# A convolution moved to TensorE, late expert splits, turned blocks by VectorE and idle products in a two-layer kernel

### Which function is being tuned?

```python
# layer 0, attention part (x is the layer norm of the input)
gi = jnp.einsum('ntc,hc->nth', x, Wi)
gate, u = jnp.split(gi, 2, axis=-1)
u = jax.lax.conv_general_dilated(u.transpose(0, 2, 1), conv_w, window_strides=(1,), padding=[(K - 1, 0)], dimension_numbers=('NCH', 'OIH', 'NCH'), feature_group_count=HID) + conv_b[None, :, None]
u = u.transpose(0, 2, 1)
fg = jnp.einsum('nth,gh->ntg', u, Wg) + bg
forget, inp = jnp.split(fg, 2, axis=-1)
alpha = jnp.exp(-8.0 * jax.nn.softplus(forget_base) * jax.nn.sigmoid(forget))
beta = jnp.sqrt(1.0 - alpha ** 2 + 1e-06)
xt = beta * jax.nn.sigmoid(inp) * u
_, h = jax.lax.scan(step, ...)            # h = a * h + xx
return jnp.einsum('nth,ch->ntc', jax.nn.gelu(gate, approximate=False) * h, Wo)
# layer 0, dense mixture of 8 experts
g = jnp.einsum('bsh,ehf->ebsf', x, w_gate)
u = jnp.einsum('bsh,ehf->ebsf', x, w_up)
h = jax.nn.silu(g) * u
expert_out = jnp.einsum('ebsf,efh->ebsh', h, w_down)
out = jnp.einsum('ebsh,bse->bsh', expert_out, cw)     # cw: two softmaxes, multiplied and normalised
# layer 1, attention part: the delta rule, step by step
S = a * (S - b * (Sk[:, :, None] * k_t[:, None, :])) + b * (v_t[:, :, None] * k_t[:, None, :])
# layer 1, feed-forward part: soft mixture of 16 experts with 64 slots each
```

### What does the change do?

In the first block the convolution becomes four TensorE products for each half of the 192 channels: the projection's weights are multiplied by the taps on GpSimd beforehand, and the products read the padded, turned input at four offsets, adding up in one bank. The recurrence of a group is cut in halves (class `Recurrence`), and group G's last two forget/input products, its exponentials and its square roots move into the start of the mixture. Eighteen products on a constant tile come before the first transposes. In the mixture the weights of experts 4 to 7 (before: 6 and 7) are split by ScalarE and VectorE between the units, GpSimd's part for experts 2 and 3 comes at its start, and the side jobs stand at other units, some of them moved from VectorE to ScalarE. Behind the mixture 24 and 72 idle products stand around the last transposes. In the inversion, levels 0 to 3 leave out the products of the transpose; VectorE's 32x32 block transpose makes it from the matrix.

```diff
-LATE_EXPERTS = (E0 - 2, E0 - 1)
+LATE_EXPERTS = tuple(range(E0 // 2, E0))
...
+    def shift(self, act, nc, values, to, i):
+
+        act.wait_ge(self.inverse, i + 1)
+        for t in range(i * TPI, (i + 1) * TPI):
+            last = nc.scalar.activation(to[:, t * P:(t + 1) * P], values[:, t * P:(t + 1) * P], ACT.Identity, bias=self.mean[:, t:t + 1], scale=self.rstd[:, t:t + 1])
+        return last
...
+    def decay(self, act, nc, c, n):
+        act.wait_ge(self.fg_ps, 4 * self.g + n + 1)
+        nc.scalar.activation(self.gates(c), self.fg_bank[c][0:HC, :], ACT.Tanh, bias=self.hbg[:, c:c + 1], scale=0.5).then_inc(self.s["tanh"], 1)
+        if c < 2:
+            act.wait_ge(self.s["tanh"], n + 1)
+            nc.scalar.activation(self.half(self.al, c), self.gates(c), ACT.Exp, bias=self.rate[:, c:c + 1], scale=self.rate[:, c:c + 1]).then_inc(self.s["alpha"], 1)
+
+    def square_root(self, act, nc):
+        for c in range(2):
+            act.wait_ge(self.s["square"], c + 1)
+            nc.scalar.activation(self.half(self.h, c), self.half(self.h, c), ACT.Sqrt, bias=self.quarter, scale=-0.25).then_inc(self.s["beta_r"], 1)
+
+    def square(self, dve, nc, c):
+        dve.wait_ge(self.s["alpha"], c + 1)
+        nc.vector.tensor_tensor(self.half(self.h, c), self.half(self.al, c), self.half(self.al, c), ALU.mult).then_inc(self.s["square"], 1)
+
+    def gate_input(self, dve, nc, c):
+        dve.wait_ge(self.s["tanh"], c + 3)
+        nc.vector.scalar_tensor_tensor(self.half(self.be, c), self.half(self.be, c), 1.0, self.half(self.u, c), ALU.add, ALU.mult).then_inc(self.s["xt0"], 1)
+
+    def weigh_input(self, dve, nc, c):
+        dve.wait_ge(self.s["beta_r"], c + 1)
+        dve.wait_ge(self.s["xt0"], c + 1)
+        nc.vector.tensor_tensor(self.half(self.be, c), self.half(self.be, c), self.half(self.h, c), ALU.mult).then_inc(self.s["xt"], 1)
...
+        F.proj, G.proj = (banks[0], banks[3]), (banks[7], banks[4])
+        F.fg_bank, G.fg_bank = (banks[3], banks[0], banks[1], banks[2]), (banks[7], banks[6], banks[5], banks[1])
...
+                pool.wait_ge(wi_in, 16)
+                for c in range(2):
+                    pool.wait_ge(taps_in[c], 16)
+                    of_half = taps[:, c * TAPS * HC:(c + 1) * TAPS * HC].rearrange("p (k h) -> p k h", k=TAPS)
+                    p.tensor_tensor(of_half, of_half, wi[:, HID + c * HC:HID + (c + 1) * HC].unsqueeze(1).to_broadcast([P, TAPS, HC]), ALU.mult).then_inc(s["taps"], 1)
                 staging.low(pool, p, 0)
-                for e in range(1, LATE_EXPERTS[0]):
...
+                staging.low(pool, p, 1)
...
+                for c in range(4):
+                    F.decay(act, nc, c, c)
+                load_set(5, ACT.Sqrt)
+                act.wait_ge(s["quarter"], 1)
+                F.square_root(act, nc)
+                gelu(F)
+                gelu(G)
+                add_bias(G, 0)
+                load_set(6, ACT.Sqrt)
                 select(1)
-                act.wait_ge(s["padz"], 2)
-                act.wait_ge(first_loaded, 16 * len(first_loads))
-                for g, B in groups:
-                    act.wait_ge(s["proj_ps"], 2 * g + 1)
-                    for c in range(2):
-                        last = a.copy(B.up[:, c, :, TAPS - 1:], tile3(B.bank[(3, 0)[c]][0:HC, :], 2))
-                    last.then_inc(s["upad"], 1)
-                    act.wait_ge(s["upad"], g + 1)
-                    for c in range(2):
-                        a.activation(B.uq[:, c], B.up[:, c, :, 0:SEQ], ACT.Identity, bias=cb[:, c:c + 1], scale=cw[:, c * TAPS:c * TAPS + 1]).then_inc(s["tap"], 1)
-                    if g == 0:
-                        copy_turned(*groups[1])
-                    act.wait_ge(s["proj_ps"], 2 * g + 2)
-                    for c in range(2):
-                        last = a.activation(B.gg[:, c * STEP:(c + 1) * STEP], B.bank[1 + c][0:HC, :], ACT.Gelu)
-                    last.then_inc(s["gelu"], 1)
-
-                load_set(3, ACT.Exp)
-                act.wait_ge(s["spG"], 1)
-                for g, B in groups:
-                    for c in range(4):
-                        act.wait_ge(s["fg_ps"], 4 * g + c + 1)
-                        a.activation(B.gates(c), B.bank[FG_BANK[c]][0:HC, :], ACT.Tanh, bias=hbg[:, c:c + 1], scale=0.5).then_inc(s["tanh"], 1)
-                        if c < 2:
-                            act.wait_ge(s["tanh"], 4 * g + c + 1)
-                            a.activation(B.al[:, c * STEP:(c + 1) * STEP], B.gates(c), ACT.Exp, bias=sp[:, 10 + c:11 + c], scale=sp[:, 10 + c:11 + c]).then_inc(s["alpha"], 1)
-                    load_set(4 + g, ACT.Sqrt)
-                    act.wait_ge(s["quarter"], 1)
-                    act.wait_ge(s["beta"], g + 1)
-                    a.activation(B.h, B.h, ACT.Sqrt, bias=quarter[0:HC, :], scale=0.25).then_inc(s["beta_r"], 1)
+                select(2)
                 next_norm.square_root(act, nc, 0)
+                add_bias(G, 1)
+                load_set(7, ACT.Exp)
...
+                def convolve(B, c):
+                    pe.wait_ge(s["xT"], B.g + 1)
+                    pe.wait_ge(s["taps"], c + 1)
+                    for k in range(TAPS):
+                        last = mm(B.bank[1 + c][0:HC, :], taps[:, (c * TAPS + k) * HC:(c * TAPS + k + 1) * HC], B.xT[:, :, k:k + SEQ],
+                                  start=k == 0, stop=k == TAPS - 1)
+                    last.then_inc(s["u_ps"], 1)
...
+                pe.wait_ge(s["warm"], 1)
+                for _ in range(WARM):
+                    mm(banks[7][:, :], warm[:, 0:P], warm[:, :], start=True, stop=True)
...
+                turn(F)
+                convolve(F, 0)
+                convolve(F, 1)
+                turn(G)
                 pe.wait_ge(loaded, 16 * len(loads))
-                for g, B in groups:
-                    pe.wait_ge(s["u"], g + 1)
-                    pe.wait_ge(s["gelu"], g + 1)
-                    for c in range(4):
-                        for k in range(2):
-                            last = mm(B.bank[FG_BANK[c]][0:HC, :], wg[:, k * 2 * HID + c * HC:k * 2 * HID + (c + 1) * HC],
-                                      B.u[:, k * STEP:(k + 1) * STEP], start=k == 0, stop=k == 1)
-                        last.then_inc(s["fg_ps"], 1)
-                pe.wait_ge(s["y"], 1)
-                recurrence_out(nc, groups[0][1], wo).then_inc(s["out_ps"], 1)
+                pe.wait_ge(s["u"], 2)
+                for c in range(4):
+                    forget_input(nc, F, c)
+                pe.wait_ge(F.s["tanh"], 2)
+                project(F)
+                convolve(G, 0)
+                project(G)
+                pe.wait_ge(F.s["tanh"], 4)
+                recurrence_out(pe, nc, F, wo, F.bank[2]).then_inc(s["out_ps"], 1)
+                convolve(G, 1)
+                pe.wait_ge(s["u"], 4)
+                pe.wait_ge(s["gelu"], 4)
+                for c in range(2):
+                    forget_input(nc, G, c)
...
-                for g, B in groups:
-                    for k, (before, after) in enumerate((("tap", "tap1"), ("tap1", "tap2"), ("tap2", "u"))):
-                        dve.wait_ge(s[before], g + 1 if k else 2 * g + 2)
-                        for c in range(2):
-                            last = tap(v, B, c, k + 1)
-                        last.then_inc(s[after], 1)
-                    if g == 0:
-                        staging.high(dve, v.tensor_copy, 2)
-                        staging.high(dve, v.tensor_copy, 3)
-                staging.high(dve, v.tensor_copy, 4)
...
+                F.square(dve, nc, 0)
+                F.square(dve, nc, 1)
+                F.gate_input(dve, nc, 0)
+                F.gate_input(dve, nc, 1)
+                staging.high(dve, v.tensor_copy, 2)
+                for c in range(2):
+                    F.weigh_input(dve, nc, c)
+                    F.scan(dve, nc, c)
+                for c in range(2):
+                    dve.wait_ge(s["gelu"], c + 1)
+                    F.gate(dve, nc, c)
+                staging.high(dve, v.tensor_copy, 3)
...
+def forget_input(nc, B, c):
+
+    for k in range(2):
+        last = nc.tensor.matmul(B.fg_bank[c][0:HC, :], B.wg[:, k * 2 * HID + c * HC:k * 2 * HID + (c + 1) * HC], B.half(B.u, k), start=k == 0, stop=k == 1)
+    last.then_inc(B.fg_ps, 1)
...
-        TURN, COPY = (None, 19), (None, 19)
-        LOGITS, CENTRE, EXPS, WEIGHTS, ROWS, SPREAD = ((1, 20), (2, 21), (3, 22), (4, 23), (8, 27), (9, 28))
-        SLOTS_MEAN, SLOTS_ROOT, SLOTS_NORM, TURN_SLOTS, COPY_SLOTS = 22, 25, 26, 37, 37
-
-        INPUT, SCAN, GATE, OUT, ADD, ROOT, NORM = 0, 1, 2, 3, 4, 6, 10
+        TURN, COPY = (None, 24), (None, 25)
+        LOGITS, CENTRE, EXPS, WEIGHTS, ROWS = ((1, 25), (2, 26), (3, 27), (4, 28), (8, 32))
+        SPREAD = (range(9, 25, 2), range(33, 41))
+        SLOTS_MEAN, SLOTS_ROOT, SLOTS_NORM, TURN_SLOTS = 30, 32, 34, 41
+
+        OUT, ADD, ROOT, NORM = 7, 8, 10, 14
```

(88 more changed lines are left out.)

419 lines of the change are left out of this document (204 added, 215 removed).

### Where does the old version spend its time?

How to read it: one execution, slowest core, us unless ns; L and a number is a source line. 1 busy time by engine, 2 the same in 40 slices (tenths; PEclk the granted TensorE clock), 3 DMA queues, 4 the chain that set the end, 5 groups by cost and what they waited for, 6 DMA issues and landing times. The chain is left out here.

```text
span 442.2 us, 6147 instructions; the slowest of 8 cores (438.6 to 442.2 us)
## 1 busy us (share of the span) xinstructions
PE 369.4 (84%) x2121; PEld 294.0 (66%) x2121; DVE 290.8 (66%) x656; ACT 224.6 (51%) x459; POOL 197.1 (45%) x190
## 2 busy tenths in 40 slices
PE   0827749959999998988995589996968999899996
PEld 0302337737787677766883578995846686799995
DVE  3699977875369637758657376447777766455454
ACT  5735735726655664467741241022386677864430
POOL 1369442445767775754572535202013451534320
PEclk9968858999999999999897599999899999999999
DMA  6962700000000000000000297000020000000001
GB/s 161 248 175 90 180 1 1 0 0 2 1 1 1 0 1 0 1 1 1 1 0 0 70 304 197 1 1 0 2 95 2 1 1 2 0 2 1 1 0 50
DMA packets 18607, 17.69 MB, mean 40 GB/s; under 512 B 2768, under 2 KB 15024, under 8 KB 18448
## 3 DMA queue, kind: packets, MB, share of 16 engines
q1 hardware_dynamic: 18432, 17.23, 13.9%
q10 hardware_dynamic: 144, 0.07, 0.1%
HBM read 16.76 MB, written 0.52 MB: 39 GB/s over the span
## 5 line engine op out<-in xcount | busy, mean ns | idle before, releaser
L985 POOL TENSOR_TENSOR m_hT_low<-m_hs,m_hT_high 128x512 fp32r<-128x512 f32 x63 | 82.8, 1322 | 57.9 <-ACT m_hT_high L938 57.9
L1129 DVE TENSOR_TENSOR m_hs<-m_hs,bank 128x512 f32<-128x512 f32 x64 | 43.5, 683 | 49.9 <-ACT m_hs L932 26.8
L938 ACT CAST m_hT_high<-m_hs 128x512 fp32r<-128x512 f32 x64 | 39.6, 618 | 26.9 <-DVE m_hs L1129 26.8
L932 ACT ACTIVATE m_hs<-bank 128x512 f32<-128x512 f32 x64 | 38.4, 600 | 28.0 <-PE bank L134 27.7
L132 PE MATMUL bank<-m_xT_high,up_high 128*128 128x512 f32 x64 | 31.2, 487 | 3.7 <-DVE m_hs L1129 3.6
L877 PE MATMUL bank<-m_hT_high,down_high 128*128 128x512 f32 x64 | 26.4, 413 | 3.2 <-DVE m_hT_low L1205 2.2
L1397 POOL CAST l_slots_high<-l_slots_now 128x512 fp32r<-128x512 f32 x8 | 4.9, 610 | 53.8 <-DVE l_slots_now L2011 53.8
L2108 DVE SCALAR_TENSOR_TENSOR second_work<-bank,kept_bu,second_work 128x256 f32<-128x256 f32 x32 | 14.0, 480 | 22.2 <-ACT second_work L1857 22.2
L132 PE MATMUL bank<-m_xT_high,gate_high 128*128 128x512 f32 x64 | 26.3, 411 | 1.5 <-DVE m_xT_low L1024 1.5
L134 PE MATMUL bank<-m_xT_high,gate_low 128*128 128x512 f32 x64 | 26.2, 410 | 0.0
L133 PE MATMUL bank<-m_xT_low,gate_high 128*128 128x512 f32 x64 | 26.1, 407 | 0.0
(11 more groups left out here) (502 smaller groups left out, 1096.2 us busy)
## 6 DMA issues: line engine op xcount, KB each, us to landing
wg<-in_Wg_dram SPq DMA_DIRECT2D x1, 2048.0 KB, 11.6
wu<-in_Wu_dram SPq DMA_DIRECT2D x1, 2048.0 KB, 18.9
stage<-in_w_gate_dram SPq DMA_DIRECT2D x4, 256.0 KB, 3.7
stage<-in_w_up_dram SPq DMA_DIRECT2D x4, 256.0 KB, 4.2
stage<-in_w_down_dram SPq DMA_DIRECT2D x4, 256.0 KB, 5.6
spread<-in_w_gate_dram SPq DMA_DIRECT2D x4, 256.0 KB, 4.7
spread<-in_w_up_dram SPq DMA_DIRECT2D x4, 256.0 KB, 4.8
spread<-in_w_down_dram SPq DMA_DIRECT2D x4, 256.0 KB, 5.7
```

The source lines that it names most:

```text
L932: nc.scalar.activation(hs[m % DEPTH][:, :], gate_bank[m % 2][:, :], ACT.Silu).then_inc(s["silu"], 1)
L938: nc.scalar.copy(hT[m % DEPTH][0][:, :], hu[m % DEPTH]).then_inc(s["hh"], 1)
L985: nc.gpsimd.tensor_tensor(hT[m % DEPTH][1][:, :], hu[m % DEPTH], hT[m % DEPTH][0][:, :].bitcast(F32), ALU.subtract).then_inc(s["h"], 1)
L1129: v.tensor_tensor(hu[m % DEPTH], hs[m % DEPTH][:, :], up_bank[m % 2][:, :], ALU.mult).then_inc(s["hu"], 1)
```

### How long did it take before?

| | before |
|---|---|
| time, median of 3 runs | 444.26 us (443.88 to 444.43) |
| profiled execution: time, span of its slowest core | 443.98 us, 442.2 us |
| PE, DVE, ACT, POOL busy | 369.4, 290.8, 224.6, 197.1 us |
| granted clock, mean of a core | 0.934 to 0.942 |
| first product of the mixture | 65.63 us |
| last expert product of the mixture | about 239 us |
| first product of the third block | 248.73 us |
| chain that ended last, PE share | 32% |

### What was expected?

The kernel was taken as one long chain on three stages, the first bound by group F's chain, not one busy engine. Terms -17 + 5 - 5 - 1.5 = -18.5 us gave 425.8 us, range 417 to 435.

### Did it help?

The edit saved 4.7% of the run time.

The changed kernel takes 424.3 us (median of 10 runs) against 444.1 us before; the ratio is 0.953 (95% interval 0.9505 to 0.956), 20 to 21 us less. The forecast was 425.8 us with a range of 417 to 435.

What follows compares the result with a forecast made beforehand.

Steps and rivals of the forecast that it cites:

- first block 17 us shorter: Ahead of the mixture: the first mixture product should start near 48 us instead of 65.63, 17 us sooner.
- The step that failed: First block, VectorE: group G's taps no longer precede group F's scans and the halves overlap, 6 to 9 us more.
- The start of the forget products near 20 us instead of 30.4: First block, TensorE: with the convolution there, group F's forget products start near 20 us instead of 30.42, about 10 sooner.
- the 7.3 foreseen: First block, TensorE: a group's eight convolution products at 0.92 us each take 7.3 us, starting near 12 us.
- Given back in the mixture, 5 us foreseen: Mixture: group G's ScalarE work holds the first two units about 4 us; two experts' extra splits cost 1 us.
- The 1 us written down for the later splits: Mixture: two experts' extra splits cost ScalarE and VectorE some 4 us each, mostly hidden under products; 1 us counted.
- The inversion, -7 + 2 us: Third stage: four levels of two groups drop 7 us of transpose products; VectorE's transposes in the chain take 2 back.
- The idle products, -1.5 us: Behind the mixture: idle products remove the slow clock at the 6.46 us gap, worth about 1.5 us.
- the gap itself: Gap of 6.46 us at 248.73 us: the idle products would remove its slow clock, not the gap.
- The rival: Mixture's first twenty units bound by ScalarE and VectorE, VectorE transposes lengthen every level; about 447 us; chance of slower 0.04.

### Why the prediction came out

The forecast said: first block 17 us shorter, 5 us given back in the mixture, 5 us won in the inversion, 1.5 us by the clock, 425.8 us in all. Measured were 424.3 us. The total is near, but in part by luck: one step behind it had the wrong reason, and one term is much too large.

**Main cause.** The gain is 20 to 21 us of 444.1, and 17.3 us of it lie before the mixture, whose first product comes at 48.2 us instead of 65.5 (means of the cores compared). Two things make most of them, and neither does it alone. The convolution on TensorE lets the first group's forget products start 10.4 us sooner (19.9 instead of 30.3): with the convolution put back in the changed kernel they started at 29.3, the first mixture product was 9.6 us later, and the time was 432.2 us. The late expert splits, with the second group's taps gone as well, shorten the way from there to the output products by 8.4 us (15.3 instead of 23.8), as VectorE's casts, and GpSimd's subtractions that slow them, leave the chain: with only two experts' splits put back ahead of it that way was about 23 us, the first mixture product 8.7 us later and the time 429.5 us. With the convolution alone in the kernel before, the first mixture product was 4.9 us sooner (ratio 0.989); with the first group's forget products moved ahead in TensorE's queue besides, it came no sooner (ratio 0.996).

**The step that failed.** "VectorE no longer has group G's taps before group F's scans, and the halves overlap; I estimate 6 to 9 us more": the size was met (8.4 us between the first group's forget and output products), but by luck, as the reason is not enough. The prediction gave the whole 17 us to the convolution and the halves, and counted the expert splits only as a cost. The second group's taps do count: with the convolution alone in the kernel before, that way was 17.0 us, but from forget products that started only at 32.1 us, when VectorE's casts were nearly over. When the forget products start early, the casts take the taps' place: in the kernel before with the convolution moved and those products put first, nine casts stood there, eight of them at 1.5 us instead of 0.42 as GpSimd subtracted beside them; the alphas were ready at 33.0 us and their square began at 36.97 on one core, and in the mean the output products waited another 3.7 us in TensorE's queue behind the second group's forget products.

The halves, the other half of that reason, shortened nothing that the rows show: from the first square to the output products it took 11.1 us after and 9.6 before, and at best the square begins with the first half's alpha, 0.9 us ahead of the second's. A part that the prediction did not name is the clock, as the forget products take 7.1 us instead of 9.7 (before, the granted clock was 0.72 from 30 to 41 us on core 3; after, 1.00 from 18 to 30 us on core 7). How much the second group's late exponentials bring was not taken apart.

**The start of the forget products near 20 us instead of 30.4** held: 18.2 to 21.4 us on six cores. The convolution's products took 7.1 us, as the 7.3 foreseen, on two of these cores and 8.8 on the other four. It needs the order of the queue as well: in the kernel before with the convolution moved and the old order, they started at 31 to 33 us.

**Given back in the mixture, 5 us foreseen,** measured 1.2 us net (0.7 with all cores of the kernel before). The mixture is a pipeline of 64 units, and the lead is how much sooner than before a unit's first gate product starts. The mechanism at its start was right: the first silu came 5.5 us behind the first gate product instead of 1.7, 3.8 us later where about 4 were foreseen, though with two table loads in front of it and not three or four. TensorE waited 3.2 us for the second group's activations, and the lead shrank from 15.5 to 9.4 us by unit 4 (core 7). The term was mis-sized because what follows was not priced. By unit 22 the lead was 17.7 us. It fell to 8.9 by unit 59, where TensorE's two longest waits, 1.9 and 1.6 us, ended on ScalarE's side jobs, the first of them moved there from VectorE, and it was 13.1 at the last transposes, 2.8 us more than at the last unit. The 1 us written down for the later splits cannot be separated from this.

**The inversion, -7 + 2 us,** was right in mechanism and near in size: the change drops eight sets of transpose products, 7.1 us of TensorE's time, and with them back the third block was 4.1 us longer. VectorE's transposes take 0.71 us each. The Trainium skill, page "VectorE: DVE Perf Modes", section "The three transpose paths", says that VectorE turns only blocks of 32 by 32; the change fits that, as the levels from 4 on keep their products, but no run here shows the limit.

**The idle products, -1.5 us,** were worth about twice that behind the mixture: without them the third block was 2.9 us longer and its first four transposes took 1.09 us instead of 0.63. The two effects do not add up, 4.1 and 2.9 us where the third block gained 5.7 in all; why was not taken apart. The eighteen at the start bring about 1 us (without them too, the first mixture product came 1.1 us later), which the prediction left out. That the gap itself would stay was right but for 1 us (7.5 to 6.5): before, the last norm's inverse root was a GpSimd power of 1.02 us; after, it is a 0.2 us ScalarE root and a 0.2 us reciprocal.

**The rival,** a mixture bound by ScalarE and VectorE for twenty units, did not come: from unit 8 to unit 22 the lead over the kernel before grew by 4 us.

### What carries over to other kernels?

Before moving work off a busy engine, look at what stands next in that engine's queue: the freed time goes to it first, and the chain gains only if side work is moved out of the way too. The same holds for the engine that gets the work: the order of its queue decides whether an early result is used early, and it did so here at the forget products and again at the output products. And VectorE's casts were cheapest while GpSimd rested, 0.42 us instead of 1.5.

### What did the runs show of the hardware?

VectorE's fp32 to fp32r casts of 128x512 between SBUF tiles took 0.42 us alone and 1.5 us in a row beside GpSimd's subtractions of 1.45 us, at GpSimd's pace. Two squares took 0.69 us each while GpSimd rested (in the changed kernel with the convolution put back) and 3.4 us together beside it. Six taps took 4.3 us while GpSimd rested and 10.3 us beside it. Which engine pays is not fixed: in the kernel before, six casts from 30.2 to 32.2 us (core 3) kept their 0.42 us, and the subtraction that began beside them took 2.75 us.
